# Value tiles woven into the second layer's projections, and the order of ScalarE's work in the first layer's attention

**Trace summary.** One profiled execution on the slowest core, in us unless ns is written; L12 is line 12 of the kernel. 1 busy time (PEld: TensorE's weight loads), 2 busy tenths in 40 slices (PEclk: granted clock), 3 DMA queues, 4 the chain that ended last, 5 costly groups with the idle time before them and its releaser, 6 DMA issues. The chain is left out here.

```text
span 420.8 us, 8521 instructions; the slowest of 8 cores (411.4 to 420.8 us)
## 1 busy us (share of the span) xinstructions
PE 376.8 (90%) x3165; PEld 338.8 (81%) x3165; DVE 256.5 (61%) x784; ACT 226.2 (54%) x592; POOL 90.1 (21%) x92
## 2 busy tenths in 40 slices
PE   0998989999998999979999999998898879999885
PEld 0898777677677899969999999998898757766785
DVE  2466556999936629616666666679545523776453
ACT  3354526888925433316656656664435362898351
POOL 4000002600000303232333234275000216600000
PEclk9999988999999759979999999999999966999999
DMA  7959807000004402973879999994051000000001
GB/s 190 215 100 201 149 2 237 2 1 4 0 2 112 150 0 94 381 265 127 314 256 292 302 280 230 243 245 180 0 173 31 0 2 0 2 1 2 2 2 39
DMA packets 15945, 50.75 MB, mean 121 GB/s; under 512 B 3209, under 2 KB 6672, under 8 KB 14112
## 3 DMA queue, kind: packets, MB, share of 16 engines
q0 software_dynamic: 4704, 33.03, 25.4%
q1 hardware_dynamic: 11200, 17.18, 16.8%
HBM read 48.08 MB, written 2.12 MB: 119 GB/s over the span
## 5 line engine op out<-in xcount | busy, mean ns | idle before, releaser
L931 PE MATMUL Ef_ring<-all_oall,Ef_raw 128*128 128x128 f32 x440 | 55.8, 280 | 0.5 <-issue 0.5
L931 PEld LDWEIGHTS Ef_ring<-all_oall,Ef_raw 128*128 128x128 f32 x440 | 53.2, 197 | 0.9 <-issue 0.9
L1034 ACT ACTIVATE Ef_gate<-Ef_ring 128x256 f32<-128x256 f32 x42 | 16.1, 384 | 41.7 <-PE Ef_ring L931 41.7
L1428 ACT ACTIVATE L0t_prob<-L0t_s,L0t_least 128x130 f32<-128x130 f32 (+1 forms) x64 | 33.1, 532 | 8.8 <-DVE L0t_least L1479 7.8
L1479 DVE CUSTOM_DVE_ANT_0 L0t_s<-L0t_s,L_biastile 128x130 f32<-128x130 f32 (+1 forms) x64 | 29.6, 521 | 4.1 <-PE L0t_s L1326 4.0
L1117 DVE TENSOR_TENSOR all_oall<-Ef_ring,Ef_gate 128x256 f32<-128x256 f32 x28 | 11.9, 424 | 24.3 <-ACT Ef_gate L1034 24.2
L949 PE MATMUL Ef_y<-E_w2h,Ef_hidhi 128*128 128x256 f32 x84 | 25.9, 309 | 0.4 <-DVE Ef_hidhi L1140 0.4
L1479 DVE CUSTOM_DVE_ANT_0 L1t_s<-L1t_s,later_mask 128x258 f32<-128x258 f32 (+1 forms) x32 | 17.4, 584 | 10.9 <-PE L1t_s L1326 10.8
L951 PE MATMUL Ef_y<-E_w2l,Ef_hidhi 128*128 128x256 f32 x84 | 23.6, 280 | 0.0
L1128 DVE TENSOR_TENSOR E_w2l<-Ef_raw,E_w2h 128x512 fp32r<-128x512 f32 x30 | 22.3, 744 | 1.1 <-ACT E_w2h L1049 0.3
L1341 PE MATMUL L0t_t<-all_identf,L0t_prob 128*128 128x128 f32 x160 | 21.1, 280 | 1.9 <-ACT L0a_probt L1440 1.1
(11 more groups left out here) (445 smaller groups left out, 1101.2 us busy)
## 6 DMA issues: line engine op xcount, KB each, us to landing
L_biastile<-fwd_scr SPq DMA_DIRECT2D x4, 1032.0 KB, 15.9
W_raw<-in_gu SPq DMA_DIRECT2D x1, 1408.0 KB, 9.0
fwd_scr<-tok_fwd SPq DMA_DIRECT2D x1, 1296.0 KB, 18.9
tok_raw<-in_w SPq DMA_DIRECT2D x2, 512.0 KB, 6.4
W_raw<-in_ff SPq DMA_DIRECT2D x1, 1024.0 KB, 5.3
F_raw<-in_ff SPq DMA_DIRECT2D x1, 1024.0 KB, 7.5
all_landing<-in_wqkv SPq DMA_DIRECT2D x1, 768.0 KB, 10.9
W_raw<-in_down SPq DMA_DIRECT2D x1, 768.0 KB, 10.5
```

The costliest lines, as they stand in the source:

```text
L931: mm = pe.matmul(to[:, i * P:(i + 1) * P], w[:, k, m * P:(m + 1) * P], picked[u % 2][:, k, :], start=(k == 0), stop=(k == KT - 1), skip_gr ...
L1428: ins = act.activation(prob[n % 2][:, plan.P_AT[b]:plan.P_AT[b] + w], s_ps[:, at + plan.AT[b]:at + plan.AT[b] + w], ACT.Exp, scale=-1.0, b ...
```

**Timings so far.**

- time, median of 3 runs: 421.64 us (419.68 to 421.82)
- profiled execution: 422.65 us, span of its slowest core 420.8 us
- cores' spans: 411.4 to 420.8 us
- TensorE busy: 376.8 us (90%)
- VectorE busy: 256.5 us (61%)
- ScalarE busy: 226.2 us (54%)
- GpSimd busy: 90.1 us (21%)

**Task.**

```python
h = tok_ffn(x)                                  # relu gate, 256 -> 512 -> 256
h = concatenate([cls_tok, h], axis=1)           # 513 tokens
h = h + L0_attn(layernorm(h))                   # qkv with bias, causal, relative position bias, layer norm behind
h = h + L0_ffn(layernorm(h))                    # 7 routed experts, top 2, and a shared one
h = h + L1_attn(layernorm(h))                   # below
h = h + L1_ffn(layernorm(h))                    # gelu, 256 -> 1024 -> 256, router factors

def L1_attn(x):
    q = (x @ W_q).reshape(b, t, 16, 16).transpose(0, 2, 1, 3)
    lat = layernorm(x @ W_dkv) * ln_gamma + ln_beta      # 64 wide
    k = (lat @ W_uk).reshape(b, t, 16, 16).transpose(0, 2, 1, 3)
    v = (lat @ W_uv).reshape(b, t, 16, 16).transpose(0, 2, 1, 3)
    q, k = apply_rope(q), apply_rope(k)
    scores = where(causal, q @ k^T / 4, -inf)
    return (softmax(scores) @ v) merged by heads @ W_o
```

**Patch.** In `project` with `rope`, a value tile is made after each of the projections 1 to 5, in bank 0 of `sel_ps[0]`, and copied by VectorE in that step; the selection into `sel_ps[0]` waits for that copy, and the selection into `sel_ps[1]` goes first. Each selection has two or three `keep_busy` products ahead of it. ScalarE moves the selections before it makes the step's high part. In the first layer's attention, ScalarE copies the transposes of the head before ahead of the last stage's exponential, and the first four heads have 3, 0, 2 and 2 `keep_busy` products instead of 3 each. Low parts on GpSimd are made in pieces of 256 columns.

```diff
 def preload / first / split_first (the same in each):
-                last = pool.tensor_tensor(lo, raw, hi.bitcast(F32), ALU.subtract)
+                for k, n in pieces(raw):
+                    last = pool.tensor_tensor(lo[:, k, n], raw[:, k, n], hi[:, k, n].bitcast(F32), ALU.subtract)
...
 class FullPlan:
+    FIRST_BUSY = (3, 0, 2, 2)
 class OwnPlan:
+    FIRST_BUSY = (3, 3, 3, 3)
...
 def attention, TensorE:
                     if n < HG:
-                        keep_busy(3)
+                        keep_busy(plan.FIRST_BUSY[n])
 def attention, ScalarE:
                     for g, blocks in enumerate(plan.STAGES):
+                        if g == G - 1 and G > 1 and n >= 1:
+                            copy_turned(n - 1)
                         act.wait_ge(least_done, G * n + g + 1)
...
-                    if m >= 0:
+                    if m >= 0 and (G == 1 or n == H):
                         copy_turned(m)
...
 def project:
-    ON_ACT = (0, 1) if rope else (0,)
+    ON_ACT = (1, 0) if rope else (0,)
+    ORDER = (1, 0) if rope else (0, 1)
+    NV = len(V_TILES)
...
+                def keep_busy(s):
+
+                    g = ORDER[0]
+                    if s >= 1:
+                        pe.wait_ge(act_moved, len(ON_ACT) * (s - 1) + 1)
+                    for _ in range(3 if s == 0 or s >= NS - LAG else 2):
+                        pe.matmul(sel_ps[g][:, 0, 0:P], identity, identity, start=True, stop=True, skip_group_check=True)
+
                 def select(s):
...
+                    if rope:
+                        keep_busy(s)
                     pe.wait_ge(lo_done, s + 1)
-                    for g in range(2):
+                    for g in ORDER:
+                        if rope and g == 0:
+                            pe.wait_ge(v_copied, min(s + LAG, NV))
...
+                def values_between(i):
+
+                    a, n = V_TILES[i]
+                    if i >= LAG:
+                        pe.wait_ge(act_moved, len(ON_ACT) * (i - LAG + 1))
+                    elif i >= 1:
+                        pe.wait_ge(v_copied, i)
+                    for k in range(kt_v):
+                        mm = split_product(pe, sel_ps[0][0:n, 0, 0:D], v_xh[:, k, a:a + n], v_xl[:, k, a:a + n],
+                                           v_hi(k), v_lo(k), k == 0, k == kt_v - 1)
+                    mm.then_inc(v_mm, 1)
...
+                    if rope and 1 <= s <= NV:
+                        values_between(s - 1)
                     if s >= LAG:
                         select(s - LAG)
-                for i in range(len(V_TILES)):
-                    values(i)
+                if not rope:
+                    for i in range(NV):
+                        values(i)
...
 ScalarE:
                 for s in range(NS + LAG):
+                    if rope and s >= LAG:
+                        move(s - LAG)
                     if s < NS:
...
-                    if s >= LAG:
-                        for g in ON_ACT:
-                            act.wait_ge(sel_mm, 2 * (s - LAG) + g + 1)
-                            to, from_ps = moved_to(s - LAG, g)
-                            act.activation(to, from_ps, ACT.Copy).then_inc(act_moved, 1)
+                    if not rope and s >= LAG:
+                        move(s - LAG)
...
 VectorE, behind the step's low part:
+                    if rope and 1 <= s <= NV:
+                        copy_values(s - 1, sel_ps[0][0:V_TILES[s - 1][1], 0, 0:D])
```

More of the change, by code:

```diff
@@ L236, in _, with pieces @@
                     beside["sync"](sp)
+PIECE = 256
+def pieces(t):
+    return [(k, slice(a, min(a + PIECE, t.shape[2]))) for k in range(t.shape[1]) for a in range(0, t.shape[2], PIECE)]
 def preload(ph, name, loads, clear=()):
@@ L298, in low @@
             raw, hi, lo = parts[i]
-            return pool.tensor_tensor(lo[:, :, :], raw[:, :, :], hi[:, :, :].bitcast(F32), ALU.subtract)
+            for k, n in pieces(raw):
+                ins = pool.tensor_tensor(lo[:, k, n], raw[:, k, n], hi[:, k, n].bitcast(F32), ALU.subtract)
+            return ins
         return start, high, low, wait
@@ L1529, with project @@
 HROWS = 4 * HD
-def project(nc, name, *, jobs, w_v, vst, rope=False, v_bias=None):
+def project(nc, name, *, jobs, w_v, vst, identity, rope=False, v_bias=None):
     parts = [(j, c) for j, job in enumerate(jobs) for c in range(len(job["chunks"]))]
@@ L1586, in values @@
                     if i < NB:
-                        pe.wait_ge(half_done if rope else lo_done, NS - NB + i + 1)
+                        pe.wait_ge(lo_done, NS - NB + i + 1)
                     else:
@@ L1604, in _, with move @@
                         mm.then_inc(mm_done, 1)
+                    if rope and 1 <= s <= NV:
+                        values_between(s - 1)
                     if s >= LAG:
                         select(s - LAG)
-                for i in range(len(V_TILES)):
-                    values(i)
+                if not rope:
+                    for i in range(NV):
+                        values(i)
             @block.scalar
             def _(act):
+                def move(s):
+                    for g in ON_ACT:
+                        act.wait_ge(sel_mm, 2 * s + ORDER.index(g) + 1)
+                        to, from_ps = moved_to(s, g)
+                        act.activation(to, from_ps, ACT.Copy).then_inc(act_moved, 1)
                 for s in range(NS + LAG):
+                    if rope and s >= LAG:
+                        move(s - LAG)
                     if s < NS:
@@ L1623, in _, with copy_values, heads @@
                                            bias=jobs[j]["bias"]).then_inc(hi_done, 1)
-                    if s >= LAG:
-                        for g in ON_ACT:
-                            act.wait_ge(sel_mm, 2 * (s - LAG) + g + 1)
-                            to, from_ps = moved_to(s - LAG, g)
-                            act.activation(to, from_ps, ACT.Copy).then_inc(act_moved, 1)
+                    if not rope and s >= LAG:
+                        move(s - LAG)
             @block.vector
             def _(dve):
+                def copy_values(i, v):
+                    n = V_TILES[i][1]
+                    dve.wait_ge(v_mm, i + 1)
+                    for half in range(2):
+                        def heads(t):
+                            return t.rearrange("p (g s j) d -> p g s j d", s=2, j=HG)[:, :, half, :, :]
+                        to = heads(vst[0:n, i, :, HD * half:HD * (half + 1)])
+                        some = heads(v.rearrange("p (h d) -> p h d", d=HD))
+                        if v_bias is None:
+                            ins = dve.tensor_copy(to, some)
+                        else:
+                            ins = dve.tensor_tensor(to, some, heads(v_bias[0:n, :].rearrange("p (h d) -> p h d", d=HD)), ALU.add)
+                    ins.then_inc(v_copied, 1)
                 for s in range(NS + LAG):
@@ L1658, in _ @@
                             dve.tensor_copy(to, from_ps).then_inc(dve_moved, 1)
[L1659 to L1672, removed]
+                    if rope and 1 <= s <= NV:
+                        copy_values(s - 1, sel_ps[0][0:V_TILES[s - 1][1], 0, 0:D])
+                if not rope:
+                    for i in range(NV):
+                        copy_values(i, ps[(NS + i) % NB][0:V_TILES[i][1], 0, 0:D])
             if rope:
@@ L1944, in split_first @@
                 pool.wait_ge(first_high, k + 1)
-                pool.tensor_tensor(lo[:, k, :], raw[:, k, :], hi[:, k, :].bitcast(F32), ALU.subtract)
+                for a in range(0, 11 * P, PIECE):
+                    n = slice(a, min(a + PIECE, 11 * P))
+                    pool.tensor_tensor(lo[:, k, n], raw[:, k, n], hi[:, k, n].bitcast(F32), ALU.subtract)
         with Phase(nc, "L0") as l0:
@@ L2040, in vit_tower @@
                     project(nc, "L0q", jobs=jobs, w_v=(KT, part(wh, 2 * D, D), part(wl, 2 * D, D), hi, lo), vst=vst,
-                            v_bias=v_bias)
+                            identity=identf[:, :], v_bias=v_bias)
                 with Phase(nc, "L0a") as ph:
@@ L2176, in vit_tower @@
                                 w_v=(1, part(wk[0], 2 * D, D), part(wk[1], 2 * D, D), lat_hi, lat_lo), vst=vst1,
-                                rope=True)
+                                identity=identf[:, :], rope=True)
                     prob_t = [l1.sb(f"probt{i}", [P, HG, OwnPlan.RW]) for i in range(2)]
```

**Effect.** The kernel now needs 0.78% less time.

The kernel takes 419.07 us (median of 20 runs) where the kernel before takes 421.85 us (median of 20 runs). Disturbed runs, in which one die ran slower than the other, are left out of this comparison and of every later ratio and mean over runs; the ratio of the others is 0.9922, with a 95% interval of 0.9899 to 0.9945. That is 3.3 us less, and faster by more than 0.5%.

A forecast was written before the change was run, and what follows sets the result against it. Chains between engines, not one engine, hold up the second layer's projections and first layer's attention; -0.8 (weaving) - 2.1 (warm-up) - 1.4 (fillers) + 2.4 (copy order) = -1.9 us, so 419.7 us, between 416.2 and 423.2.

The forecast's parts named there:

- the splits in pieces are off the path on GpSimd: GpSimd's low parts made in pieces: claimed to lie off the critical path, with no term in the sum.
- The woven projections: Second layer's projections: weaving removes 3.7 us, value copies add about 2.4 and fillers 0.5 or so; 0.8 us off.
- The 3.7 us of lone values: End of second layer's projections: time from ScalarE's last move to VectorE's last value copy, with nothing but values; weaving removes it.
- The warm-up: Start of the phase after second layer's projections: fuller TensorE keeps its clock, 4.26 to about 2.1 us, 2.1 us off.
- the copy's term: First layer's attention: last scores now stand between last exponential and transposes, 0.15 us in each of 16 heads, 2.4 us on.
- The fillers' 1.4 us less: First layer's attention: second head's fillers (1.65 us) stand directly ahead of its transposes; without them about 1.4 us go.
- The attention's sum: First layer's attention: the fillers' 1.4 us off and the copy order's 2.4 us on, taken together.

**Why the prediction was right in its outcome, and where its sum failed.**

The forecast was 419.7 us, a gain of 1.9 us, with a range of 416.2 to 423.2 us. Measured were 419.07 us, a ratio of 0.9922 or 3.3 us less.

**The main cause.** The gain is that of two of the four parts: the low parts on GpSimd made in pieces of 256 columns, and the second layer's values woven into the projections. With these two alone the kernel ran at 0.9913 (0.9881 to 0.9945) of the kernel before; with the other two alone, the attention's copy order and its fewer fillers, at 0.9990 (0.9960 to 1.0021). How the gain divides is read from the stages and not from times, as the pieces alone measured 1.0012 (0.9915 to 1.0109) and the woven projections alone 1.0067 (1.0005 to 1.0129). In the profile of the two together the experts' end is 1.5 us shorter, the projections 0.6 us and the warm-up 1.2 us. The mean core over the runs gained 4.4 us (416.7 to 412.4), so about 1.1 us of it is not traced to a stage.

**The step that failed: "the splits in pieces are off the path on GpSimd".** GpSimd is off the path, but its long instructions held up VectorE, which is on it in the experts' last tiles. There VectorE makes the low parts, the rests that the rounded high parts of the f32 weights and activations leave: a 128x512 low part takes 0.68 us as a rule and took 2.48 us against a subtraction of 1,024 columns a partition on GpSimd, and a 128x128 one took 1.91 instead of 0.28 us. In pieces the longest was 1.26 us, and the stretch from the clearing of the value tile on GpSimd to the last expert product fell from 28.19 to 26.69 us in the mean; in the four other kernels run without the pieces it took 28.2 to 28.3 us. The forecast counted nothing for it. The Trainium skill, in "SBUF — State Buffer", section "SBUF: two separate sides", says that VectorE and GpSimd share a pair of ports that goes to one whole instruction at a time, also where VectorE's operation has two SBUF inputs and GpSimd's reads SBUF, and that the other waits. The trace agrees: the operations that grew to 1.91 and 2.48 us have two SBUF inputs and end 0.15 and 0.55 us behind GpSimd's instructions (281.22 against 281.07 us, 285.17 against 284.62). The wait seems to go both ways: one low part of 128x512 began 0.39 us behind GpSimd's subtraction of 768 columns (278.71 against 278.32 us) and kept its 0.68 us, and there the GpSimd instruction is the long one, 2.75 us where one of 1,024 columns took 2.37. The change leaves GpSimd's casts whole, and the operation of 1.26 us ends 0.29 us behind one of them.

**The woven projections: right in kind.** Forecast were 0.8 us less for the projections; measured 0.58 in the whole change (22.10 to 21.52 us). The 3.7 us of lone values did go, but most of them came back in the steps: on core 2 TensorE waits 1.23 us for the first value copy and 0.32 to 0.35 us for each of the last three. What holds the clock in this stage, the woven values, the fillers (products that nobody reads) ahead of the selections or the order of ScalarE's moves, was not tried apart.

**The warm-up: right in kind, too large.** These products, which nobody reads, stand ahead of the second layer's attention. Forecast were 2.1 us less. Four of eight cores take 2.4 us, the others 3.8 to 4.2; before, seven of eight took 4.2 to 4.6. The mean falls by 0.96 us. At full clock it takes 2.4 us and not the 2.1 that the forecast put, and half of the cores did not have that clock.

**The attention: the copy's term was right at full clock, the fillers' was not kept, and the sum missed the clock.** The copy's order was put at 2.4 us more, for 16 heads; 15 heads have such a copy, and at full clock it costs 2.2 us (47.0 to 49.2, with that order alone). The fillers' 1.4 us less is 1.1 to 1.2 us at the first transposes, but with the fewer fillers alone the clock falls to 0.50 on six of eight cores in the next heads, and the stretch from first to last transposes takes up to 51.7 us there, against 46.8 on the two that hold it. In the whole change this stretch grows by 3.55 us, not by 2.4. Behind it the routing, up to the experts' first indirect load, gains 1.2 us (24.53 to 23.33), which the forecast did not have either. By these stages the two edits cost 1.1 us; in the time of the kernel with only them nothing is seen, within -1.7 to +0.9 us.

So the outcome was right, and its sum partly by luck. By the stage means the forecast's terms came to 0.6 us less for the weaving (forecast 0.8), 1.0 less for the warm-up (2.1) and 1.1 more for the attention with the routing (1.0), and the experts' last tiles gave the 1.5 less that was left out. Together that is 1.9 us less, the forecast's own figure, as the term left out made up for the warm-up put too large. The attention's sum is near only because the routing gave back what the lower clock cost in the heads. The measured gain is larger, 3.3 us; the rest is not traced to a stage. Also not settled is why an edit in the attention moves the granted clock of the routing some 20 us later, and why the woven projections alone measured 1.0067 (1.0005 to 1.0129) with a mean core that was no slower (415.3 us against 416.0).

**What to carry to other kernels.**

An instruction on an engine that is off the path can still block one that is on it: where a long GpSimd operation overlaps VectorE operations with two SBUF inputs, compare the longest and the median duration of the same VectorE line (2.48 against 0.68 us here), and cut the GpSimd operation in pieces. When the time is the maximum over eight cores whose clocks differ, judge an edit by its own stage on all cores and by pairs of edits; the four edits alone measured 1.0001 to 1.0067 here, with intervals of 0.6 to 1.0% to either side. Fillers that look like pure cost may be what holds the clock, so their price is read from the granted clock of the stretch behind them (0.87 to 0.93 on six of eight cores with fewer fillers, 0.98 to 1.00 on all eight before).

**What the runs showed of the hardware.**

The clock after the attention depends on what the attention did. In the first part of the routing, with the same instructions in the same order, none of the eight cores held 1.00 before (clock 0.68 to 0.94, 12.1 to 15.6 us); with the copy ahead of the last exponential alone all eight held it (11.6 us); with that copy and fewer fillers four took 11.6 us, one 12.1, and three 15.8 or 15.9 at 0.67. In the four profiles with the attention as before none of 32 cores took under 12.1 us. The traces give no rule for it.

The VectorE operations that GpSimd held up, all with two SBUF inputs, ended a set time behind its instruction on all eight cores, before and after: 0.14 to 0.15 us for 128 columns, 0.28 to 0.29 for 256 and 0.55 for 512, whether GpSimd cast or subtracted.

Cutting GpSimd's work costs GpSimd more than it looks: four subtractions of 256 columns took 3.49 us where one of 1,024 took 2.37. Part of that looks like a wait for VectorE: the longest of the four, 1.17 us, ends at 289.62 us, 0.58 us behind a low part that VectorE ended at 289.04. For weights that GpSimd splits during the first layer's attention, 1,408 columns took 3.2 us in one, and a piece of 256 columns took 0.72 to 0.75 us in the median of each core.
